# Query projections moved between the output projections of an attention pass

### Which function is being tuned?

```python
x = L0_attn_hidden_states                                  # (2, 1024, 256)
x = x + layernorm(attention(layernorm(x), Wq, Wk, Wv, Wo, bo))
x = x + layernorm(moe(layernorm(x), ...))                  # 8 experts of 176, a shared one of 704

def attention(h):                                          # 32 heads of 64, 8 groups of keys and values
    q, k, v = rope(h @ Wq), rope(h @ Wk), h @ Wv
    scores = (q @ k.T + alibi) / sqrt(64)
    scores = 30 * tanh(scores / 30)
    probs = softmax(where(causal, scores, -inf))
    return (probs @ v) @ Wo + bo
```

### Which lines change?

On TensorE, the query projections of the first pair go from after units 6 and 8 to after units 2 and 6, and the second output projection of the second pair goes from after unit 6 to after unit 4. The waits for the banks' readers follow the new order. On VectorE, the rotation of the first half of the queries stands ahead of the inverse row sums of the first chunk; that of the second half is finished at the end of the first pair, where it used to be finished in the second pair. In the second pair the output sum of the earlier chunk comes before the split of the context.

```diff
--- before.py
+++ after.py
@@ -635,19 +635,19 @@
                 before = not (first and b == 0 and p == 0)
                 more = not (last and b == B - 1)
                 hoisted = not more and p == 1
-                projections = NPROJ + 2 * n + 2 + (2 if more and p == 1 else 0)
+                projections = NPROJ + 2 * n + 2 + (2 if more and p == 1 else 1 if more and v == 4 else 0)
                 if v == 1 and before:
                     if b == 0 and p == 1:
                         pe.wait_ge(wo_ready, g + 1)
                     project_out(m - 2, 1 - p, 0, projections)
-                if v == (3 if hoisted else 6 if p == 1 else 4) and before:
+                if v == (3 if hoisted else 4) and before:
                     project_out(m - 1, 1 - p, 1, projections)
-                if more and p == 0 and v in (6, 8):
-                    if b == B - 1 and v == 6:
+                if more and p == 0 and v in (2, 6):
+                    if b == B - 1 and v == 2:
                         pe.wait_ge(wq_ready, g + 2)
                     if before:
-                        pe.wait_ge(y_added, m)
-                    queries(n + 1, (b + 1) % B, v // 8)
+                        pe.wait_ge(y_added, m - (v == 2))
+                    queries(n + 1, (b + 1) % B, v // 6)
                 if hoisted:
                     if v in (5, 6):
                         i = 2 * v - 10
@@ -1381,13 +1381,15 @@
                         if before:
                             inverse_sums(m - 1, 1)
                             normalise(m - 1, 1)
-                            if more and p == 1:
-                                rope_parts(i + 1, 1)
                             add_out(m - 2, b if p == 1 else 1 - b, 0)
                             split_context(m - 1, 1)
                         else:
                             dve.wait_ge(rope_done, NPRE)
                             dve.wait_ge(ks1_stored, 16)
+                        if more and p == 0:
+                            rope_products(i, 0, [(rope_done, i)])
+                            rope_parts(i, 0, [(qs_in[k], QT * (n + 1)) for k in range(2)]
+                                       + ([(last_k_stored, 16 * 3)] if first and b == 0 else []))
                         inverse_sums(m, 0)
                         if early:
                             if before:
@@ -1399,13 +1401,10 @@
                                     new_x_norm(0, half)
                             normalise(m, 0)
                             split_context(m, 0)
-                        elif p == 0:
-                            if before:
-                                add_out(m - 1, 1 - b, 1)
-                            normalise(m, 0)
-                            split_context(m, 0)
                         else:
                             normalise(m, 0)
+                            if before:
+                                add_out(m - 1, b if p == 1 else 1 - b, 1)
                             split_context(m, 0)
                         if early and p == 0:
                             attention_norm(0, 0)
@@ -1416,16 +1415,11 @@
                                 transposed(NB // 2 + i, SD[:, i % 2, :])
                         diagonal_sums(n, p, 0)
                         if more and p == 0:
-                            rope_products(i, 0, [(rope_done, i)])
+                            rope_products(i + 1, 1, [(rope_done, i + 1)])
                         diagonal_sums(n, p, 1)
-                        if more and p == 1:
-                            add_out(m - 1, b, 1)
-                        if more and p == 0:
-                            rope_parts(i, 0, [(qs_in[k], QT * (n + 1)) for k in range(2)]
-                                       + ([(last_k_stored, 16 * 3)] if first and b == 0 else []))
                         diagonal_sums(n, p, 2)
                         if more and p == 0:
-                            rope_products(i + 1, 1, [(rope_done, i + 1)])
+                            rope_parts(i + 1, 1)
                         if early and p == 1:
                             router_read(0, SD[:, 0, :])
 
```

### What did one profiled run look like?

How to read it: one execution, slowest core, us unless ns; L and a number is a source line. 1 busy time by engine, 2 the same in 40 slices (tenths; PEclk the granted TensorE clock), 3 DMA queues, 4 the chain that set the end, 5 groups by cost and what they waited for, 6 DMA issues and landing times.

```text
span 1362.8 us, 20726 instructions
## 1 busy us (share of the span) xinstructions
PE 1231.9 (90%) x6448; PEld 844.5 (62%) x6448; DVE 911.1 (67%) x1378; ACT 759.9 (56%) x976; POOL 614.5 (45%) x550
## 2 busy tenths in 40 slices
PE   5988989889898988989889898898777899999997
PEld 4745656556565655656556565565445788888886
DVE  7748577685866858677595776848767856455554
ACT  4465666666566665656656566655753444233333
POOL 2466556665565664656565566655551430000000
PEclk9989989999999999999999999998878999999998
DMA  4694250523405144150532505235101210000000
GB/s 160 228 284 95 55 132 1 132 52 81 116 16 131 29 102 90 41 131 7 124 68 63 131 0 131 46 79 117 39 26 53 82 47 1 16 1 15 0 15 15
DMA packets 56518, 100.68 MB, mean 74 GB/s; under 512 B 25449, under 2 KB 31977, under 8 KB 56073
## 3 DMA queue, kind: packets, MB, share of 16 engines
q1 hardware_dynamic: 56475, 100.14, 28.5%
HBM read 34.89 MB, written 14.81 MB: 36 GB/s over the span
## 4 chain that ended last, share of the span: by engine, by line
PE 61%; DVE 18%; issue 8%; SPq 8%; DMA 3%; ACT 1%; DVEq 0%; POOL 0%; ACTq 0%
PE PS L457 22%; PE PS L588 14%; PE PS L569 7%; PE PS L570 7%; PE PS L723 6%; SPq L366 5%; PE PS L604 3%; DMA QSb<-ST 3%; SPq L369 2%; DVE ts L1181 2%; DVE ST L1196 1%; DVE EO L1187 1%; DVE EO L1180 1%; DVE EO L1188 1%; DVE ST L1198 1%
## 5 line engine op out<-in xcount | busy, mean ns | idle before, releaser
L878 ACT ACTIVATE PR<-PS 128x1024 f32<-128x1024 f32 (+1 forms) x320 | 301.2, 941 | 346.6 <-PE PS L570 342.0
L569 PE MATMUL PS<-QSa,KKa 128*128 128x512 f32 (+3 forms) x768 | 272.7, 366 | 71.2 <-DMA QSb<-ST 50.4
L898 ACT ACTIVATE PR<-PR 128x1024 f32<-128x1024 f32 (+1 forms) x320 | 313.5, 980 | 0.0
L588 PE MATMUL PS<-PR,VS 128*64 128x512 f32 (+3 forms) x1536 | 303.0, 525 | 0.0
L1038 POOL TENSOR_SCALAR_AFFINE_SELECT PR<-PR 128x256 f32<-128x256 f32 x256 | 138.3, 555 | 280.9 <-ACT PR L898 280.9
L570 PE MATMUL PS<-QSb,KKb 68*128 68x512 f32 (+3 forms) x768 | 261.8, 357 | 0.0
L569 PEld LDWEIGHTS PS<-QSa,KKa 128*128 128x128 f32 x768 | 148.4, 193 | 137.8 <-issue 101.6
L588 PEld LDWEIGHTS PS<-PR,VS 128*64 128x64 f32 x1536 | 105.1, 145 | 164.0 <-issue 149.3
L457 PE MATMUL PS<-XTh,WF 128*128 (+1 forms) x528 | 179.3, 400 | 3.5 <-DVE yacc L1461 1.8
L1047 POOL TENSOR_TENSOR sumf<-sumf,PR 128x1024 f32<-128x1024 f32 x64 | 155.8, 2434 | 10.6 <-POOL sumf L1047 8.6
L570 PEld LDWEIGHTS PS<-QSb,KKb 68*128 68x128 f32 x768 | 149.9, 195 | 15.0
(11 more groups left out here) (138 smaller groups left out, 2126.6 us busy)
## 6 DMA issues: line engine op xcount, KB each, us to landing
QSa<-ST SPq DMA_DIRECT2D x256, 128.0 KB, 2.5
QSb<-ST SPq DMA_DIRECT2D x128, 128.0 KB, 2.5
KKa<-ks_scratch SPq DMA_DIRECT2D x64, 128.0 KB
WFr<-in_wf SPq DMA_DIRECT2D x17, 384.0 KB, 3.0
ks_scratch<-ST SPq DMA_DIRECT2D x6, 1024.0 KB, 4.2
v_scratch<-V SPq DMA_DIRECT2D x2, 2048.0 KB, 7.7
KKb<-ks_scratch SPq DMA_DIRECT2D x32, 128.0 KB
VS<-v_scratch SPq DMA_DIRECT2D x16, 256.0 KB, 3.0
```

Source lines behind the costliest of these rows:

```text
L569: pe.matmul(dst, KKa[b][:, keys], QSa[:, 2 * p + hh, q], start=True, stop=False)
L588: mm = pe.matmul(CTX[s0 // CH][DH * hh:DH * (hh + 1), s0 % CH:s0 % CH + w], VS[b][:, t, :], PR[:, u % NP, col:col + w], start=v in CHUNK_S ...
L878: act.activation(PR[:, u % NP, 0:w], SC[:, u % 2, 0:w], ACT.Tanh, scale=1.0 / (CAP * DH ** 0.5)).then_inc(tanh_done, 1)
L898: act.activation(PR[:, u % NP, 0:w], PR[:, u % NP, 0:w], ACT.Exp, scale=CAP).then_inc(exp_done, 1)
```

### How fast was the old version?

| | before |
|---|---|
| time, median of 3 runs | 1363.86 us (1362.31 to 1364.35) |
| profiled execution: its own time | 1364.48 us |
| profiled execution: span | 1362.8 us |
| TensorE matmul busy | 1231.9 us (90%) |
| VectorE busy | 911.1 us (67%) |
| ScalarE busy | 759.9 us (56%) |
| GpSimd busy | 614.5 us (45%) |
| granted TensorE clock, mean | 0.958 of full speed |

### What did the forecast say?

The prediction took TensorE to bound the attention stage. From 1363.9 us it took off 73 us of waits and slow matmuls and added 15 us for late output sums: 1306 us, range 1287 to 1336 us.

### Did it help?

Faster: a run takes 4.2% less time than it did.

The changed kernel takes 1306.85 us, median of 4 runs (1303.09 to 1309.86), against 1364.0 us before (1362.31 to 1364.35, 4 runs): a ratio of 0.9582, 95% interval 0.9549 to 0.9615. The profiled execution took 1309.63 us.

A forecast was written before the change was run, and what follows sets the result against it.

The forecast's parts named there:

- The main cause: TensorE, attention stage: second query projection ends about 6 us earlier against the next scores, so the 49.3 us wait goes.
- Time in hand: Second projection's end to first score: 20.4 us of TensorE work, projection to landing about 17.5 us, 2.9 us in hand.
- The gain: TensorE, around the moved-query wait: 49.3 us of waiting plus about 13 times 1.8 = 23 us of slow matmuls, 73 us.
- The loss: VectorE, first pair: a late output sum holds the second query projection; 1 us a pass allowed, 15 us in all.
- the wait for row sums: TensorE, attention stage: this wait, 13.0 us before the change, should about stay.
- The rival: First pair: rotation ahead of inverse sums makes VectorE the bound; 6 us a pass over 15, about 1381 us; slower 0.06.

### Why was the prediction right, and where two errors cancelled?

The forecast was 1306 us with a range of 1287 to 1336 us; measured were 1306.85 us. The steps:

**The main cause.** The forecast said that TensorE waits 4.1 us in each pass because the queries for the next pass are moved too late, that the second query projection and its rotation would end sooner against the scores that need them, and that the wait would go. That is the main cause of the measured gain: the wait for moved queries, 62.4 us in 15 passes (3 of them stand in the trace without a releaser), is gone from all of them. Two runs tie it to its parts. With the new place of the projections and of their rotation alone, the output projection put back, the kernel took 1311.1 us, and 14 of the 15 passes had no such wait. With everything new but the end of the rotation, which went back behind the inverse row sums, it took 1370.3 us, and 34 us of that wait were there again. So the early end of the rotation is needed. That the projection has to be early for it is argued, as no run moved the rotation alone: before, the projection ended at 518.65 us and its rotation at 528.97, 10.3 us later, where the changed kernel takes 8.0 us for it. By these traces I estimate that the rotation alone could have saved 2.3 us of the 4.1 us wait. Moving the output projection alone gave 1321.2 us. The two parts together give 57 us where apart they give 52 and 42, as both work on the same stall.

**Time in hand.** The forecast had the second query projection about 6 us sooner against the scores. It is 4.0 us sooner (20.0 us from its end to the first score, 16.0 us before); it is the end of the rotation that is 6.3 us sooner. The forecast's own count of TensorE's work in between, 20.4 us, fits 4 and not 6, and was nearly right. It also counted 2.9 us between the landing of the queries and their first use. In the trace of the changed kernel the rotation ends at 499.42 us; with the 9.7 us from there to the first score that before had (528.97 to 538.70) the queries are there at 509.1, and TensorE comes to them at 511.35: 2.2 us in hand. The run with the output projection put back, which brings TensorE there about 1.5 us sooner, had still no wait in 14 of 15 passes.

**The gain was mis-sized.** The forecast took 49.3 us of waiting and 13 times 1.8 us of slow matmuls, 73 us. In the second head pairs, where they stood, it is 89.9 us. The step that missed is the count: the row that names the moved queries gives 12 waits, but 15 passes have one, and the other three (13.1 us) are in a row of the same matmul with no releaser. The size of a single one was right: 4.1 + 1.8 = 5.9 us, and second pairs went from 28.8 to 22.98 us.

**The loss was mis-sized too.** For output sums that come late the forecast allowed 1 us a pass, 15 us, and it left the wait for row sums at 13.0 us. The new wait is 2.0 us in 14 passes, TensorE runs slowly after it in 10 of them, and the wait for row sums halved: 36.3 us. The forecast saw the place (the second query projection held by the output sum) and saw that single VectorE operations stretch in this part of a pass, but its 1 us a pass was not worked out from what such an operation costs, and slow matmuls behind the new wait were not in it. Nor was VectorE as full as it counted: it is busy for 24.3 of 32.1 us in a first pair, where the forecast had 26 of 28.6 us. A run in which one of GpSimd's sums was made narrow, 8 of 512 columns of each head, shows where the loss comes from: VectorE's cast of the rotated queries went from 2.60 to 0.69 us, the wait and all slow matmuls behind it went, and the kernel took 1262.2 us.

The two errors, 17 us too little gain and 21 us too little loss, cancelled. That the number was hit within 1 us is luck; the mechanism, the direction and the place of the new cost were forecast.

**The rival.** VectorE as the bound of the first pair, 6 us lost a pass and 1381 us, did not come: the loss is 2.6 us a pass. It was not empty. With the output sum moved ahead of the inverse row sums the wait of 2.0 us and the slow matmuls were gone, worth 43 us by their own size, but the kernel took 1291.9 us, only 15 us less. VectorE then had no pause left in this part of a pass, and the row sums waited for it, 14.3 us in 15 waits, besides one of 6.9 us in the last pass, where the changed kernel waits 5.6 us.

### What carries over to other kernels?

- Count a repeated wait by the passes of the loop, not by the row that names a releaser: the same wait can also stand in a row without one. The distance between two landmarks in each pass shows it whole, slow matmuls included.
- When an operation moves on one engine, look at what the other engines run at its new place. Here a cast that came to stand beside a GpSimd sum took 1.9 us longer, and through a wait and the clock that cost 45 us in all.
- Two changes that shorten the same stall do not add up; ask of each what it does alone.

### What did the runs show of the hardware?

A cast from SBUF to SBUF of 128x1024 f32 on VectorE took 0.69 us with little beside it on GpSimd and 2.60 us when a GpSimd sum of 128x1024 had begun 0.74 us ahead of it; it ended 0.54 us behind that sum, so it looks as if it waited for it and then ran. Shorter overlaps fit: with the end of the rotation put back, one that began at 531.54 us beside a sum that ended at 532.64 ended 0.56 us behind it, and with the output sum moved ahead, one that began at 538.90 beside a sum that ended at 540.55 ended 0.55 us behind it. Beside GpSimd's masks the cast took 0.80 us in the kernel before: it began at 518.17, a first mask ended at 518.42, and the cast 0.55 us later, while the next mask, begun at 518.38, took 0.86 us where the first took 0.41. The Trainium skill, page SBUF — State Buffer, section Who interferes with whom, says that a VectorE cast in a mode that uses two ports and a GpSimd instruction lock each other out, the later one waiting in full. The trace agrees: 536.49 for the end of the sum, 537.03 for that of the cast. No row names the mode of the cast; it takes 0.69 us where a VectorE sum of the same 128x1024 takes 1.2 us.

The granted clock of TensorE fell after idle times of 2.0 us in 10 of 14 passes of the changed kernel, to half for the stretch behind it (0.51 from 542.2 to 545.4 us), and cost 1.5 us each time. With the output projection put back, after the same 2.0 us, it fell in 2 of 14. With the output projection moved alone, two shorter waits of about 0.65 and 1.9 us with 2.2 us of matmuls between them were followed by a slow stretch in at most 5 of 15 passes, and one of 4.1 us in each of the 15, as all second pairs that move queries took 28.8 us or more in the kernel before. What decides between two passes with equal waits stays open.
